# Masked cosine attention, 8192 by 8192 with 256 features: projection moved into the first row block, features less their last column, and one 512-column value matmul

**Profiler page.** How to read it: one execution, slowest core, us unless ns; L and a number is a source line. 1 busy time by engine, 2 the same in 40 slices (tenths; PEclk the granted TensorE clock), 3 DMA queues, 4 the chain that set the end, 5 groups by cost and what they waited for, 6 DMA issues and landing times.

```text
span 2133.2 us, 45284 instructions
## 1 busy us (share of the span) xinstructions
PE 2097.3 (98%) x15744; PEld 1567.4 (73%) x15744; DVE 1530.9 (72%) x1840; ACT 1558.9 (73%) x1681; POOL 95.6 (4%) x73
## 2 busy tenths in 40 slices
PE   7899999999999999999999999999999999999997
PEld 5677777777777777777777777777777777777775
DVE  4876777767676776767667676776867677676765
ACT  4677777777777777777777777777777777777774
POOL 5600000000000000000000000000000000000000
PEclk9999999999999999999999999999999999999999
DMA  9887677667677675776767667677666777676770
GB/s 255 234 171 143 130 157 142 145 141 148 138 142 150 135 165 119 144 155 129 167 122 163 137 122 168 127 157 142 143 142 133 152 142 149 136 143 141 145 149 10
DMA packets 287034, 311.02 MB, mean 146 GB/s; under 512 B 12064, under 2 KB 274720, under 8 KB 287008
## 3 DMA queue, kind: packets, MB, share of 16 engines
q1 hardware_dynamic: 287008, 310.69, 69.2%
HBM read 298.06 MB, written 12.58 MB: 146 GB/s over the span
## 4 chain that ended last, share of the span: by engine, by line
issue 95%; DMA 2%; PE 1%; DVE 1%; SPq 1%; ACT 0%; POOL 0%; POOLq 0%; DVEq 0%; ACTq 0%
DMA k_split<-ph 1%; PE acc L593 1%; SPq L189 0%; DMA ex<-x 0%; PE sc L580 0%; DVE ex L421 0%; ACT qh L328 0%; POOL rstd L319 0%; SPq L198 0%; DVE ql L411 0%; DVE ph L414 0%; ACT xh L348 0%; POOLq L177 0%; SPq L194 0%; ACT ph L331 0%
## 5 line engine op out<-in xcount | busy, mean ns | idle before, releaser
L630 PE MATMUL acc<-xh,ph 128*128 (+1 forms) x4096 | 1126.2, 275 | 1.9 <-DVE pl L455 1.8
L633 PE MATMUL acc<-xh,pl 128*128 (+1 forms) x4096 | 1118.5, 273 | 0.0
L632 PE MATMUL acc<-xl,ph 128*128 (+1 forms) x4096 | 1113.5, 272 | 0.0
L535 DVE SCALAR_TENSOR_TENSOR ex<-mask,ex 128x1024 f32<-128x1024 int8 x512 | 625.9, 1222 | 550.2 <-ACT ex L387 550.2
L387 ACT ACTIVATE ex<-sc 128x1024 f32<-128x1024 f32 x512 | 524.4, 1024 | 505.2 <-PE sc L611 488.5
L455 DVE TENSOR_TENSOR pl<-ex,ph 128x1024 f16<-128x1024 f32 x512 | 623.6, 1218 | 0.0
L340 ACT ACTIVATE packed<-raw 128x1024 int8<-128x1024 int32 x512 | 542.4, 1059 | 5.8 <-DMA raw<-adj 5.8
L369 ACT CAST ph<-ex 128x1024 f16<-128x1024 f32 x512 | 531.5, 1038 | 0.6 <-DVE ex L535 0.4
L632 PEld LDWEIGHTS acc<-xl,ph 128*128 128x128 f16 x4096 | 404.1, 99 | 103.2
L630 PEld LDWEIGHTS acc<-xh,ph 128*128 128x128 f16 x4096 | 399.9, 98 | 104.6 <-issue 2.8
L633 PEld LDWEIGHTS acc<-xh,pl 128*128 128x128 f16 x4096 | 397.3, 97 | 56.2
(11 more groups left out here) (55 smaller groups left out, 409.3 us busy)
## 6 DMA issues: line engine op xcount, KB each, us to landing
raw<-adj SPq DMA_DIRECT2D x512, 512.0 KB, 7.9
x_row<-x SPq DMA_DIRECT2D x80, 128.0 KB, 8.8
out<-y SPq DMA_DIRECT2D x64, 128.0 KB, 8.7
pl<-x_t SPq DMA_DIRECT2D x8, 512.0 KB, 7.2
k_split<-ph SPq DMA_DIRECT2D x16, 256.0 KB, 4.9
kk<-k_split SPq DMA_DIRECT2D x16, 256.0 KB, 8.6
ex<-x_t SPq DMA_DIRECT2D x4, 512.0 KB, 7.1
y<-x SPq DMA_DIRECT2D x16, 128.0 KB, 6.2
```

What stands on the lines that cost most here:

```text
L535: nc.vector.scalar_tensor_tensor(both, mask[:, half, :, STEP * pair:STEP * (pair + 1)].rearrange("p n a -> p a n"), 0.0, both, ALU.is_gt, ...
L630: nc.tensor.matmul(acc[:, t, 0:XW], ph[:, slot, cols], xh_u, start=(first and u == 0), stop=False)
L632: nc.tensor.matmul(acc[:, t, 0:D], ph[:, slot, cols], xl_u, start=False, stop=False)
L633: last = nc.tensor.matmul(acc[:, t, 0:XW], pl[:, slot, cols], xh_u, start=False, stop=(last_step and u == STEP - 1))
```

**Starting point.**

| | before |
|---|---|
| time, median of 3 runs | 2137.28 us (2134.33 to 2140.57) |
| span of the profiled execution | 2133.2 us |
| PE busy | 2097.3 us (98%), 15744 matmuls |
| DVE busy | 1530.9 us (72%) |
| ACT busy | 1558.9 us (73%) |
| POOL busy | 95.6 us (4%) |
| DMA busy, mean rate | 69.2%, 146 GB/s |

**Task.**

```
x: 8192 x 256 fp32, adj: 8192 x 8192 int32 (about 0.2% ones, the diagonal set)
Qn, Kn = rows of x @ Wq.T and x @ Wk.T (128 wide), each divided by max(norm, 1e-4)
att    = softmax over each row of where(adj > 0, Kn @ Qn.T, -9e15)
prop   = att @ x                    (rows without a neighbour keep x)
out    = layernorm(x + 0.5 * prop + 0.5 * x)        (over the 256 columns, no scale, no shift)
```

**Patch.** Three things change together. First, the preparation goes: its work is cut into 32 halves of 256 features, and half n + 3 is projected within step n of the first row block (its squares and sums too; it is normalised and transposed in step n + 1 and split in step n + 2). Row block 0 has a loop of its own on every engine, keeps the three separate value matmuls of 256 columns (PSUM is shared with the projection), and takes its k from SBUF; blocks 1 to 15 run as before. Second, POOL subtracts each row's last feature from the other 255, and the layer norm is left as it is; the last column of the high half now holds the ones, so no tile is 257 wide. Third, xh and xl become one tensor xc, and in blocks 1 to 15 the products ph.xh and ph.xl are one matmul of 512 columns into a whole PSUM bank; DVE adds the two halves once per row block.

```diff
-        xh = sb("xh", [P, N // P, XW], FP16)
-        xl = sb("xl", [P, N // P, D], FP16)
+        xc = sb("xc", [P, N // P, 2 * D], FP16)
...
+            load_xt_half(0, 0, xt_head)
...
+            load_xt_half(0, 1, xt_loaded[0])
+            load_xt(1)
+            load_adj(0, 0, 0)
+            sp.wait_ge(projected, 2)
+            load_xt(2)
+            load_x(xs[0], 0, xs_loaded[0])
+            load_x(xs[1], 1, xs_loaded[1])
+            load_adj(0, 1, 1)
...
+            nc.gpsimd.memset(xc[:, :, DF:D], 1.0).then_inc(const_set, 1)
+            nc.gpsimd.memset(xc[:, :, D + DF:2 * D], 0.0).then_inc(const_set, 1)
...
+            def inverse_norm(h):
+                pool.wait_ge(clamped, h + 1)
+                nc.gpsimd.tensor_tensor(rn[:], ss_c[:], minus_half[:], ALU.pow).then_inc(rn_ready, 1)
...
+                nc.gpsimd.tensor_tensor(two[:, :, 0:DF], two[:, :, 0:DF], two[:, :, DF:D].to_broadcast([P, 2, DF]),
+                                        ALU.subtract).then_inc(x_diff, 1)
...
+            for h in range(AHEAD):
+                inverse_norm(h)
+            for n in range(STEPS):
+                x_less(n)
+                if n + AHEAD < STEPS:
+                    inverse_norm(n + AHEAD)
+                x_low(n)
...
+            def square(h):
+                act.wait_ge(projected, h + 1)
+                wait(act, summed, h)
+                nc.scalar.activation(sq, qk_p(h), ACT.Square).then_inc(squared, 1)
...
+            for n in range(STEPS):
+                if 2 <= n + 1 < STEPS:
+                    split(n + 1)
+                exps(n, n)
+                if n > 0:
+                    high(n - 1, (n - 1) % EB)
+                if n + AHEAD < STEPS:
+                    square(n + AHEAD)
...
+                    pack(CHUNK_STEPS * c, c % 2, n % CHUNK_STEPS)
+                x_high(n)
...
-                    nc.scalar.copy(acc_s[:, t, :], acc[:, t, 0:XW]).then_inc(acc_copied, 1)
+                    nc.scalar.copy(acc_s[:, t, :], acc[:, t, :]).then_inc(acc_copied, 1)
...
+            def sum_squares(h):
+                dve.wait_ge(squared, h + 1)
+                nc.vector.reduce_sum(ss[:], sq.rearrange("p (a h) -> p a h", h=H), AX.X).then_inc(summed, 1)
+                dve.wait_ge(summed, h + 1)
+                nc.vector.tensor_scalar(ss_c[:], ss[:], NORM_MIN_SQ, SCALE ** -2, ALU.max, ALU.mult)\
+                  .then_inc(clamped, 1)
+
+            def normalise(h):
+                dve.wait_ge(rn_ready, h + 1)
+                wait(dve, transposed, h)
...
+            for n in range(STEPS):
+                if n + 2 < STEPS:
+                    normalise(n + 2)
+                if 2 <= n + 1 < STEPS:
+                    split(n + 1)
+                n_c = n // CHUNK_STEPS * CHUNK_STEPS
+                if n >= CHUNK_STEPS and n % CHUNK_STEPS == 0:
+                    transpose_mask(n_c, 1)
+                masks(n, n_c, n)
+                if n > 0:
+                    low(n - 1, (n - 1) % EB)
+                if n + AHEAD < STEPS:
+                    sum_squares(n + AHEAD)
+                if n == 1:
+                    transpose_mask(0, 1)
+                if n % CHUNK_STEPS == CHUNK_STEPS - 1:
+                    transpose_mask(n_c + CHUNK_STEPS, 0)
...
-                sums = acc_s[:, :, D]
+                sums = acc_s[:, :, DF]
...
+                    nc.vector.tensor_tensor(acc_s[:, :, 0:DF], acc_s[:, :, 0:DF], acc_s[:, :, D:D + DF], ALU.add)\
+                      .then_inc(fin, 1)
...
-                        nc.tensor.matmul(acc[:, t, 0:XW], ph[:, slot, cols], xh_u,
-                                         start=(first and u == 0), stop=False)
-                        nc.tensor.matmul(acc[:, t, 0:D], ph[:, slot, cols], xl_u, start=False, stop=False)
-                        last = nc.tensor.matmul(acc[:, t, 0:XW], pl[:, slot, cols], xh_u, start=False,
+                        nc.tensor.matmul(acc[:, t, :], ph[:, slot, cols], x_both, start=(first and u == 0), stop=False)
+                        last = nc.tensor.matmul(acc[:, t, 0:D], pl[:, slot, cols], x_hi_u, start=False,
                                                 stop=(last_step and u == STEP - 1))
...
+            project(0)
+            project(1)
+            transpose(0)
+            transpose(1)
+            project(2)
+            for n in range(STEPS):
+                pe.wait_ge(split_lo, max(n + 1, 2))
+                scores(n, 0, n, 0)
+                if n + AHEAD < STEPS:
+                    project(n + AHEAD)
+                if n >= LAG:
+                    weighted_0(n - LAG)
+                if n + 2 < STEPS:
+                    transpose(n + 2)
```

More of the change, by code:

```diff
@@ L53, in adjacency_attention @@
     TURN = 8
-    XB = 4
     LAG = 3
-    ADJ_BETWEEN = (1, 3, 8, 10)
+    AHEAD = 3
     EB = 4
+    HK = STEP * P
     TOTAL = BLOCKS * STEPS
@@ L111, in adjacency_attention @@
         rstd = sb("rstd", [P, TB], FP32)
[L114 to L122, removed]
+        xs = [x_row[:], y[:]]
@@ L124, in adjacency_attention @@
+        sq = acc_s[:, 0, :]
+        qkn = acc_s[:, 1, :]
+        k_split = [acc_s[:, 2 + u, :].bitcast(FP16) for u in range(2)]
         acc = ctx.enter_context(nc.psum_tensor("acc", [P, TB, 512], FP32))
         sc = ctx.enter_context(nc.psum_tensor("sc", [P, 2, STEP, ROWS], FP32))
-        qk_p = [acc[:, 2 * i:2 * i + 2, :].rearrange("p a (t h) -> p (a t) h", h=2 * H) for i in range(2)]
-        qk_t, qk_t_last = sc[:, 0], acc[:, 0:2, :]
+        acc_0 = acc[:, 0:2, :].rearrange("p a (t d) -> p (a t) d", d=D)
@@ L130, in adjacency_attention, with qk_p, qk_t, k_place @@
+        qk_bank, tr_bank = acc[:, 2, :], acc[:, 3, :]
+        def qk_p(h):
+            return sc[:, 0, 0, :] if h == 1 else qk_bank
+        def qk_t(h):
+            return sc[:, 0, 1, :] if h == 1 else tr_bank
+        def k_place(h):
+            b = h // 2
+            return kk[:, b, :] if b < 2 else k_split[b % 2]
         w_loaded = sem("w_loaded")
         const_set, ident_set = sem("const_set"), sem("ident_set")
-        xs_loaded = [sem(f"xs_loaded{i}") for i in range(XB)]
-        xt_loaded, projected = [sem(f"xt_loaded{i}") for i in range(XB)], sem("projected")
@@ L149, in adjacency_attention, with with_loop @@
         block = ctx.enter_context(nc.Block())
+        def with_loop(eng, start, stop, by, body):
+            with eng.Fori(start // by, stop // by) as i:
+                body(i * by)
         def turns(eng, turn, last_apart=False):
             ends = STEPS - TURN if last_apart else STEPS
-            turn(0, 0)
-            with_loop(eng, TURN, STEPS, TURN, lambda m: turn(0, m))
+            turn(1, 0)
+            with_loop(eng, TURN, STEPS, TURN, lambda m: turn(1, m))
             def whole(i):
@@ L164, in turns @@
                 turn(BLOCKS - 1, ends)
[L166 to L178, removed]
         def wait(eng, s, value):
@@ L190, in load_x, with load_adj, load_xt @@
                                  x_tiles[b, q]).then_inc(s, 16)
-            def load_adj(i, c, slot, quads=range(QUADS)):
-                for q in quads:
+            def load_adj(i, c, slot):
+                for q in range(QUADS):
                     sp.dma_start(raw[slot][LANES * q:LANES * (q + 1)], adj_tiles[i, c, q])\
                       .then_inc(adj_loaded[slot], 16)
-            def load_xt(b, u):
-                sp.dma_start(xt[u], x_t[b]).then_inc(xt_loaded[u], 16)
-            load_xt(0, 0)
+            def load_xt(b):
+                sp.dma_start(xt[:, b % 2].rearrange("p h c -> p (h c)"), x_t[b]).then_inc(xt_loaded[b % 2], 16)
@@ L201, in _, with load_xt_half @@
+            def load_xt_half(b, j, s):
+                sp.dma_start(xt[:, b % 2, :, HK * j:HK * (j + 1)],
+                             x_t[b].rearrange("p (h c) -> p h c", h=DH)[:, :, HK * j:HK * (j + 1)]).then_inc(s, 16)
+            load_xt_half(0, 0, xt_head)
             for a, w in enumerate((w_t_q, w_t_k)):
                 sp.dma_start(w_t[:, :, H * a:H * (a + 1)], w.rearrange("(h p) n -> p h n", h=DH)).then_inc(w_loaded, 16)
[L203 to L225, removed]
@@ new lines, in _ @@
+            load_adj(0, 1, 1)
+            for n in range(STEPS):
+                if n % 2 == 0:
+                    b = n // 2
+                    if b >= 2:
+                        sp.wait_ge(split_lo, 2 * b + 2)
+                        sp.dma_start(k_store[b], k_split[b % 2]).then_inc(k_stored[b % 2], 16)
+                    if b + 3 < BLOCKS:
+                        sp.wait_ge(projected, 2 * (b + 1) + 2)
+                        load_xt(b + 3)
+                else:
+                    b = n // 2 + 2
+                    if b < BLOCKS:
+                        sp.wait_ge(x_lo, 2 * (b - 2) + 2)
+                        load_x(xs[b % 2], b, xs_loaded[b % 2])
+                if n == 1:
+                    sp.wait_ge(adj_packed, CHUNK_STEPS)
+                    load_adj(0, 2, 0)
```

(212 more changed lines are left out.)

148 lines of the change are left out of this document (70 added, 78 removed).

**Forecast.** PE was taken to bound the kernel from the first values on. 2137 - 16 (steps) + 5 (first block) + 3 (borders and end) gave about 2129 us, set to 2128 for a possibly shorter start; range 2112 to 2150.

**Outcome.** The edit saved 1.2% of the run time.

| | before | after |
|---|---|---|
| time, median | 2138.17 us (2134.33 to 2140.57, 4 runs) | 2112.05 us (2111.36 to 2113.13, 4 runs) |
| ratio after to before | | 0.9881, 95% interval 0.9864 to 0.9898 |
| span of the profiled execution | 2133.2 us | 2110.0 us |
| PE busy, matmuls | 2097.3 us, 15744 | 2076.5 us, 11904 |
| DVE, ACT, POOL busy | 1530.9, 1558.9, 95.6 us | 1549.7, 1579.6, 131.8 us |

The change is faster by 26.1 us (21.8 to 29.1 by the interval). The forecast had 9 to 10 us less.

The account below looks back on a forecast made before the run.

Parts of the forecast that it names:

- the saving of a step: Row blocks 1 to 15, value matmuls on PE: 0.03 to 0.04 us less a step over 480 steps, say 16 us less.
- the price of the first row block: First row block: DVE's loop overtakes PE, so the block ends at about 222 to 227 us, some 5 us more.
- borders and end: Wider accumulator copies at block borders and one more DVE addition ahead of the end: about 3 us more.
- a shorter start: Start of the kernel: as likely as not shorter, taking the forecast from about 2129 us to 2128.
- the old step: Middle stretch before the change: PE busy for all of 131 us, 30 matmuls a step, 3.93 us each.
- The pair of 0.325 us: Blocks 1 to 15, new value matmuls on PE: two matmuls taking 0.325 us replace a triple of 0.330 us.
- the old triple: Blocks 1 to 15, old value matmuls on PE: three at 0.110 us each, 0.330 us together.
- the loop: First row block: DVE sums, POOL's power of 1.01 us, DVE normalises; with hand-overs about 6.5 us, against PE's at most 6.2.
- the third step: First row block: put near 35 us as an estimate, with projection, norms and first mask one after another.

**Why the direction was right and the gain came out nearly three times as large.**

**The main cause.** The kernel became faster because each of the 480 steps of row blocks 1 to 15 became 47 ns shorter on PE, which bounds it there: a row block of 32 steps went from 126.15 to 124.64 us, 22.65 us in 15 blocks, of 23.2 us between the two profiled spans and 26.1 us between the medians. With the new value matmuls alone, put into the old kernel, the time fell from 2136.9 to 2117.6 us.

**What the 47 ns are.** Three runs divide the 1.51 us of a row block:

| kernel | row block | less |
|---|---|---|
| before: 257, 256, 257 columns, tiles 514 bytes apart | 126.15 us | |
| the same, tiles 544 bytes apart | 125.71 us | 0.44 |
| changed kernel, but three matmuls of 256 columns | 125.28 us | 0.43 |
| changed kernel: 512 and 256 columns | 124.64 us | 0.64 |

So 0.64 us is the saving of 256 matmuls, 2.5 ns each. The middle 0.43 us is the width. A column takes 0.42 ns in these traces (512 columns 215.8 ns, 256 columns 109.2, at a granted clock of 1.00), so of it the 16 columns less in each of 32 steps are 0.21 us. The other half comes with a width of 257, which cost 110.0 ns a matmul against 109.2 for 256, twice what one column is worth. The first 0.44 us is the place of the tiles: at 514 bytes from one to the next, every second one started at an odd multiple of 2 bytes, and its first matmul was followed after 114.2 ns instead of 110.0. Its three matmuls together lost 2.7 ns by it, and those of the other tiles 0.8 ns.

The fixed part agrees with the Trainium skill, "TensorE: Matmul & The Clock Gate", section "Wait — 56ns, not 53.3ns?", which puts a fixed cost of about 2.5 ns on each warm matmul beside its columns at 2.4 GHz. Worked out from it as an estimate, 256 columns take 109.2 ns (106.7 + 2.5) and 512 columns 215.8 ns (213.3 + 2.5), and the trace has the same. For 257 columns the same rule gives 109.6 ns; the trace of the old kernel has 112.4 ns on average behind the first matmul of each triple and 109.6 behind the third, and 110.0 behind both once the tiles lay 544 bytes apart, so there the measurement decides. By an estimate from that rule alone (8 matmuls and 16 columns less) the gain would have been 27 ns a step, 12.8 us.

**The steps that failed: the saving of a step, and the price of the first row block.** The forecast's sum was 16 us less from the steps of row blocks 1 to 15, 5 us more from the first row block, 3 us more from borders and end, and 1 us off for a shorter start. The traces show 22.65 us less, 1.85 us less, 1.3 us more. So the steps and the first block missed by about 7 us each, borders and end by 1.7. The medians lie 2.9 us further apart than the traces, which fits that the one trace of the old kernel has a short preparation (below). That the measured 2112.05 us still lies within the stated range, 2112 to 2150, at its very end, is luck.

The prediction reckoned 0.03 to 0.04 us a step, 16 us, and the measurement was 0.047 us and 22.65 us. The mechanism was right, PE bound and fewer, shorter matmuls; the term was mis-sized. It read the old step as 3.93 us from 131 us of time and 1001 matmuls. A row block read from start to start gives 126.15 / 32 = 3.942 us. The window also counts the matmuls that overlap its edges, some four of them here (131 us hold 997 at 30 in 3.942 us), and an error of 0.012 us in a step of 3.94 is a third of the difference looked for. The pair of 0.325 us was forecast exactly (215.8 + 109.2 ns), but the old triple was 0.331 us, not 0.330, because its 257-column matmuls cost more than their columns.

**The first row block: the loop was right, its length was not, and the base was a short one.** The prediction said that DVE, waiting for POOL's power, would need about 6.5 us a step and overtake PE, and that the block would end some 5 us later. In the chain of waits of the changed kernel the projections (columns: start us, length us, eight passes) lie two steps apart:

```profile
88.65 1.87 PE acc L590 x8
...
101.18 1.87 PE acc L590 x8
...
113.71 1.87 PE acc L590 x8
```

That is 12.53 us for two steps, 6.27 each. One step in the same timeline that had to wait for nothing shows PE's own work, from scores to scores 6.08 us:

```profile
49.61 0.38 PE L617 MATMUL sc<-kk,qh 128*128 128x512 f16 x1
...
50.90 1.89 PE L590 MATMUL acc<-w_t,xt 128*128 128x256 f32 x8
52.63 0.27 PE L633 MATMUL acc<-xc,ph 128*128 128x256 f16 x1
...
55.25 0.60 PE L604 MATMUL acc<-ident,acc_s 128*128 128x128 f32 x4
55.69 0.38 PE L617 MATMUL sc<-kk,qh 128*128 128x512 f16 x1
```

The wait is small, 0.14 to 0.23 us a step, because PE goes on with values and scores while DVE is held up; it shows at each projection, which waits until DVE has normalised the half before. The forecast's own sum, 35 us to the third step, 27 steps of 6.5 and three of 4, is 222.5 us; it wrote 222 to 227. The same points in PE's timeline of the changed kernel are the scores of the third step, one slow projection, the scores behind the last step with a projection, and those of row block 1:

```profile
33.09 0.38 PE L617 MATMUL sc<-kk,qh 128*128 128x512 f16 x1
...
43.30 3.42 PE L590 MATMUL acc<-w_t,xt 128*128 128x256 f32 x8 [2.52 <-DVE acc_s L417]
...
206.31 0.38 PE L617 MATMUL sc<-kk,qh 128*128 128x512 f16 x1
...
218.49 0.38 PE L617 MATMUL sc<-kk,qh 128*128 128x512 f16 x1
```

The 27 steps took 173.2 us instead of 175.5: nearly all of them 6.27 us on average, but the fourth of the block 10.3 us, with a wait of 2.52 us and a projection of 3.42 us at a granted clock of 0.59 (43 to 47 us). The block ended at 218.49 us, 6 us ahead of the middle of what the forecast wrote, and 1.8 us ahead of the old kernel (220.26 us in its trace) instead of 5 us behind it. And the old preparation is not always as short as in the one trace that the forecast had: its first scores came at 97.6 us there and at 102.5, 103.3 and 104.5 us in three other traces with the same preparation. On one chip the changed kernel took 5.2 us less than the one with the old preparation and the new values, though it alone has POOL's subtraction, and separate value matmuls in its first row block. So moving the projection is worth about 5 us, and not a loss. What makes the old preparation vary was not tried; in those traces PE waited there 18.8 to 19.8 us for the normalised values instead of 14.2.

**How far that loop binds the first block.** Taking the sums ahead of the low halves in the changed kernel was meant to shorten the loop and lengthened it: POOL's power took 1.91 us instead of 1.01 there, and the step became 6.38 us with PE's work unchanged. In that kernel each part of the loop (projection, squares, sums, power, normalisation, next projection) began within 0.2 us of the end of the one before, 6.39 us in all, so there it sets the step. In the changed kernel PE waits at the same place in every step, but for 0.14 to 0.23 us only. No run made the loop shorter. By an estimate from PE's own 6.08 us a shorter one could save at most 0.2 us in each of 27 steps, some 5 us.

**Borders and end.** The prediction put 3 us on wider accumulator copies at the block borders and on the addition ahead of the end. The end took 1.3 us more (the addition is 1.22 us). The borders took nothing: 32 steps by the starts of their matmuls (6 x 215.8 and 8 x 325.0 ns, 3.895 us) make 124.64 us, the whole row block.

**What to carry to other kernels.**

Where matmuls run back to back, their spacing decides, and a few nanoseconds times ten thousand count: use widths of 256 and 512 rather than one more, put an extra column (here the ones) inside the 256, and look at where each tile starts: multiples of 32 bytes, the only other spacing tried, gave 0.25% in the old kernel alone. Read a period from two starts far apart, not from a count in a window, when the difference looked for is one per cent. Work moved from a preparation into a PE-bound loop can save at most the time in which PE had been idle: that was 23.3 of the first 236 us in the old kernel's trace, and the move gave back about 5.

**What the runs showed of the hardware.**

- Pitch and width: the first of three matmuls on a tile, 257 columns of fp16, was followed after 110.8 ns (even tile) or 114.2 ns (odd tile) where the tiles lay 514 bytes apart, and after 110.0 ns for both where they lay 544 bytes apart. A 256-column matmul was followed after 109.2 ns.
- POOL's power of 128 x 4 values took 1.01 us while DVE waited for it, and 1.91 us when it started 0.17 us behind DVE's subtraction of two SBUF tensors (1.22 us). The Trainium skill, "SBUF — State Buffer", section "Who interferes with whom", says that a DVE tensor_tensor with both inputs in SBUF contends with GpSimd's reads, and that the order of issue decides which of two such instructions blocks. The trace agrees, the power ending 0.86 us behind the end of the subtraction.
